# Graph network on one core: PE's turns of x placed ahead of the ranks' total, and one column of every tenth attention group fetched by SyncE

### Which function is being tuned?

```python
h = x @ W1 + b1
e = concat([h[dst], h[src] - h[dst]])
m = relu(relu(e @ W2 + b2) @ W3 + b3)
x = layernorm(x + relu(segment_max(m, dst)))
# twice, with own weights, src and dst with self loops:
h = x @ W
e = leaky_relu((h @ att_src)[src] + (h @ att_dst)[dst], 0.2)
ex = exp(e - segment_max(e, dst)[dst])
alpha = ex / segment_sum(ex, dst)[dst]
out = relu(segment_sum(alpha[:, None] * h[src], dst) + bias)
# at the end: layernorm(x + out)
```

### What was edited?

In the prelude, TensorE's product for the ranks' total goes from ahead of the turns of x to behind the W1 products, and VectorE counts the rows of the first batch ahead of the ranks. The first two groups of Q gathers wait for the batches that they need instead of all. In each layer, for 17 groups (12, 22, ..., 172) SyncE reads the 128 indices of one column, thirteen in each group's turn, and issues one DMA for each row; ScalarE copies the collected column into the ring, and GpSimd gathers seven columns there.

```diff
+        STRIDE = 10
+        STEP = -(-P // STRIDE)
+        singly = [g for g in range(STRIDE + 2, NG1, STRIDE) if g in picks]
...
+        by_dma = [(j0, j1 - (g in picks) - (g in single)) for g, (j0, j1) in enumerate(groups1)]
...
+                def list_singles(i):
+                    at = layer * len(singly) + i
+                    j = groups1[singly[i]][1] - 2
+                    if at >= 2:
+                        sync.wait_ge(ones_landed[at % 2], one_value[at - 2])
+                    sync.dma_start(one_src[:, at % 2, :], t["srcL"][j:j + 1, :]).then_inc(ones_listed[at % 2], 16)
+
+                def load_singles(i, e0):
+                    at = layer * len(singly) + i
+                    if e0 == 0:
+                        sync.wait_ge(ones_listed[at % 2], list_value[at])
+                        if at >= 2:
+                            sync.wait_ge(ones_put, at - 1)
+                    e1 = min(e0 + STEP, P)
+                    _, row = nc.values_load_multi_w_load_instructions(one_src[0:1, at % 2, e0:e1], engines=[sync.engine],
+                                                                      min_val=0, max_val=NP - 1)
+                    for e in range(e0, e1):
+                        sync.dma_start(one_row[e:e + 1, at % 2, :],
+                                       H_table[bass.ds(row[e - e0], 1), :]).then_inc(ones_landed[at % 2], 16)
...
+                list_singles(0)
+                sync.wait_ge(h_stored, 16 * B * (layer + 1))
                 for g, (j0, j1) in enumerate(groups1):
+                    i, step = divmod(g, STRIDE)
+                    if i < len(singly):
+                        load_singles(i, step * STEP)
+                        if step == 1 and i + 1 < len(singly):
+                            list_singles(i + 1)
...
-            pool.wait_ge(rows_counted, B)
-            gather_q(0)
-            gather_q(1)
+            for g in range(2):
+                k_last = min((g + 1) * G, NB) - 1
+                pool.wait_ge(rows_counted, next(b for b, (k0, k1) in enumerate(batches) if k0 <= k_last < k1) + 1)
+                gather_q(g)
...
+                def put_singles(g):
+                    at = layer * len(singly) + single[g]
+                    scalar.wait_ge(summed, layer * L + groups1[g - RING1][1])
+                    scalar.wait_ge(ones_landed[at % 2], one_value[at])
+                    scalar.activation(h_ring[:, g % RING1, G1 - 2, :], one_row[:, at % 2, :], ACT.Copy).then_inc(ones_put, 1)
...
+                        if g + 1 in single and i == 5:
+                            put_singles(g + 1)
...
+            count_rows(0)
             vector.wait_ge(chunks_loaded, 48)
...
+            count_rows(1)
...
-                if q % 4 == 3 and q // 4 < B - 1:
-                    count_rows(q // 4)
+                if q % 6 == 5:
+                    count_rows(2 + q // 6)
...
+                    if g in single:
+                        vector.wait_ge(ones_put, layer * len(singly) + single[g] + 1)
...
-            tensor.wait_ge(total_made, 1)
-            tensor.matmul(ps[3][:, 0:1], lhsT=tri[:, :], rhs=total[:, 0:1], start=True, stop=True).then_inc(total_summed, 1)
-
             for q, k0 in enumerate(range(0, NB, 4)):
...
-            tensor.wait_ge(folded, 2)
-            tensor.wait_ge(pair_made, 3)
+            tensor.wait_ge(rows_made, 1)
             for q, c0 in enumerate(range(0, NP, 512)):
...
+            tensor.wait_ge(total_made, 1)
+            tensor.matmul(ps[0][:, 0:1], lhsT=tri[:, :], rhs=total[:, 0:1], start=True, stop=True).then_inc(total_summed, 1)
             tensor.wait_ge(h_biased, -(-NP // 512))
+            tensor.wait_ge(folded, 2)
+            tensor.wait_ge(pair_made, 3)
```

More of the change, by code:

```diff
@@ L152, in edge_network @@
         ad_first = sb("ad_first", [P, 1])
+        one_src, one_row = sb("one_src", [1, 2, P], I32), sb("one_row", [P, 2, W])
         ps = [ctx.enter_context(nc.psum_tensor(f"ps{i}", [P, 512], F32)) for i in range(8)]
@@ L179, in edge_network @@
         NPICK = len(by_product)
+        STRIDE = 10
+        STEP = -(-P // STRIDE)
+        singly = [g for g in range(STRIDE + 2, NG1, STRIDE) if g in picks]
+        single = {g: i for i, g in enumerate(singly)}
         q_value = totals([g % RING for g in range(NG)], [16 * (j1 - j0) for j0, j1 in groups])
@@ L184, in edge_network @@
         o_value = b_value
-        by_dma = [(j0, j1 - 1 if g in picks else j1) for g, (j0, j1) in enumerate(groups1)]
+        by_dma = [(j0, j1 - (g in picks) - (g in single)) for g, (j0, j1) in enumerate(groups1)]
         h_value = totals([g % RING1 for g in range(NG1)] * 2, [16 * (j1 - j0) for j0, j1 in by_dma] * 2)
@@ L188, in edge_network @@
         row_value = totals([g % 2 for g in by_product] * 2, [16] * (2 * NPICK))
+        one_slots = [i % 2 for i in range(2 * len(singly))]
+        list_value = totals(one_slots, [16] * len(one_slots))
+        one_value = totals(one_slots, [16 * P] * len(one_slots))
         def node_value(b, use):
@@ L212, in edge_network @@
         row_landed = [sem(f"src_row{i}") for i in range(2)]
+        ones_listed, ones_landed = [sem(f"one_src{i}") for i in range(2)], [sem(f"one_row{i}") for i in range(2)]
         tabs_stored, compact_zeroed, p_scattered, ranks_stored = (
@@ L248, in edge_network @@
             sem(n) for n in ("coded", "hot_made", "picked", "row_added", "blocks_put"))
-        scores_made, scores_exped, scaled, summed, mm_made = (
-            sem(n) for n in ("scores_made", "scores_exped", "scaled", "summed", "mm_made"))
+        scores_made, scores_exped, scaled, summed, ones_put = (
+            sem(n) for n in ("scores_made", "scores_exped", "scaled", "summed", "ones_put"))
         skip_made, last_spread, carry_made, carry_exped, state_made, state_turned = (
@@ L661, in vector_program @@
             vector.wait_ge(dve.sem, dve.n)
[L663 to L679, removed]
             vector.wait_ge(w_loaded, 16 * 15)
@@ L692, in count_rows @@
                 vector.tensor_reduce(s["s0"][:, k0:k1], below[:, k0:k1, :], AX_X, ALU.add).then_inc(rows_counted, 1)
+            count_rows(0)
+            vector.wait_ge(chunks_loaded, 48)
+            vector.tensor_tensor(fresh[:, 1:BL], chunk_dst[:, 1:BL], chunk_dst[:, 0:BL - 1], ALU.not_equal).then_inc(dve.up(), 1)
+            vector.tensor_tensor(fresh[:, 0:1], chunk_dst[:, 0:1], before[:, :], ALU.not_equal).then_inc(dve.up(), 1)
+            vector.wait_ge(dve.sem, dve.n)
+            vector.tensor_scalar(pair[:, 1, :], fresh[:, :], -BIG, None, ALU.mult).then_inc(pair_made, 1)
+            vector.tensor_tensor_scan(rank[:, :], ones[:, 0:1].to_broadcast([P, BL]), fresh[:, :], 0.0, ALU.mult, ALU.add).then_inc(dve.up(), 1)
+            vector.wait_ge(dve.sem, dve.n)
+            vector.tensor_copy(total[:, 0:1], rank[:, BL - 1:BL]).then_inc(total_made, 1)
+            vector.wait_ge(total_summed, 1)
+            vector.tensor_tensor(total[:, 1:2], ps[0][:, 0:1], total[:, 0:1], ALU.subtract).then_inc(dve.up(), 1)
+            vector.wait_ge(dve.sem, dve.n)
+            by_chunk = rank[:, :].rearrange("p (c e) -> p c e", e=P)
+            vector.tensor_copy(first_rank[:, :], by_chunk[:, :, 0]).then_inc(dve.up(), 1)
+            vector.wait_ge(dve.sem, dve.n)
+            vector.tensor_tensor(pair[:, 0, :].rearrange("p (c e) -> p c e", e=P), by_chunk,
+                                 first_rank[:, :].unsqueeze(2).to_broadcast([P, CB, P]), ALU.subtract).then_inc(pair_made, 1)
+            vector.tensor_scalar(first_rank_i[:, :], first_rank[:, :], total[:, 1:2], -1.0, ALU.add, ALU.add).then_inc(pair_made, 1)
+            count_rows(1)
             for q, k0 in enumerate(range(0, NB, 2)):
@@ L699, in vector_program @@
                                      bias["b2"][:, :].unsqueeze(1).to_broadcast([P, n, F]), ALU.add).then_inc(p_added, 1)
-                if q % 4 == 3 and q // 4 < B - 1:
-                    count_rows(q // 4)
+                if q % 6 == 5:
+                    count_rows(2 + q // 6)
+            assert NB <= 50 and B == 7
             count_rows(B - 1)
```

### What does the profiler show before the change?

One profiled execution on the slowest core, in us unless ns is written; L12 is line 12 of the kernel. 1 busy time (PEld: TensorE's weight loads), 2 busy tenths in 40 slices (PEclk: granted clock), 3 DMA queues, 4 the chain that ended last, 5 costly groups with the idle time before them and its releaser, 6 DMA issues.

```text
span 7784.9 us, 94525 instructions
## 1 busy us (share of the span) xinstructions
PE 5124.7 (66%) x25906; PEld 3114.6 (40%) x25906; DVE 3722.0 (48%) x10623; ACT 2420.8 (31%) x7395; POOL 4534.1 (58%) x4719
## 2 busy tenths in 40 slices
PE   2477777676777357677776777735777767777771
PEld 2355555555555323333333333322333333333330
DVE  2122222222222346565665666644656656665565
ACT  1111111111111233343343343423333333433333
POOL 5666666666666455555555555556555555555553
PEclk7677777878777678888888888857888888888885
DMA  4466676676666333333333333312333333333332
GB/s 108 123 176 177 175 175 174 176 177 177 174 178 177 85 83 89 88 92 88 87 92 89 87 92 88 91 56 75 91 87 88 92 89 87 91 89 91 89 90 62
DMA packets 779197, 875.07 MB, mean 112 GB/s; under 512 B 128800, under 2 KB 609525, under 8 KB 778670
## 3 DMA queue, kind: packets, MB, share of 16 engines
q1 hardware_dynamic: 622590, 559.81, 25.1%
q0 software_dynamic: 150304, 304.49, 17.5%
q10 hardware_dynamic: 5776, 4.74, 0.2%
HBM read 536.77 MB, written 331.81 MB: 112 GB/s over the span
## 4 chain that ended last, share of the span: by engine, by line
PE 42%; issue 29%; SPq 17%; DVE 5%; another core or an unknown queue 3%; ACT 2%; DMA 1%; POOL 1%; DVEq 0%; POOLq 0%; ACTq 0%
PE ps L1184 40%; SPq L301 8%; SPq L298 7%; SPq L294 1%; DVE ring_b L923 1%; SPq L306 1%; PE ps L1116 1%; DVE ring_a L877 0%; PE ps L1117 0%; PE ps L1127 0%; DVE ring_a L884 0%; PE ps L1162 0%; POOL ring_a L417 0%; DMA work<-P_compact 0%
## 5 line engine op out<-in xcount | busy, mean ns | idle before, releaser
L450 POOL DMA_INDIRECT ring_a<-H_table,src_i x2784 | 2669.3, 959 | 2030.4 <-DVE ring_b L923 1237.1
L1184 PE MATMUL ps<-work,ring_a 128*128 128x390 bf16 x9576 | 1957.3, 362 | 573.8 <-issue 509.9
L391 POOL DMA_INDIRECT ring_a<-Q_table,src_i x1563 | 1497.1, 958 | 898.4 <-issue 419.1
L1184 PE MATMUL ps<-work,ring_b 128*128 128x390 bf16 x7182 | 1463.5, 343 | 793.5 <-issue 788.1
L1184 PEld LDWEIGHTS ps<-work,ring_a 128*128 128x128 bf16 x9576 | 996.2, 106 | 1577.4 <-issue 1025.8
L578 ACT ACTIVATE code<-src_row,code_bias 128x128 int16<-128x128 int32 x2052 | 636.7, 388 | 2611.2 <-DVE ring_b L877 2573.3
L877 DVE TENSOR_TENSOR ring_a<-code,ps 128x896 bf16<-128x896 int16 x1368 | 842.3, 616 | 1253.0 <-remote 1030.3
L792 DVE TENSOR_TENSOR_SCAN work<-tab_flat,work,ps 128x512 f32<-128x512 bf16 x390 | 498.5, 1278 | 1656.9 <-remote 573.2
L1184 PEld LDWEIGHTS ps<-work,ring_b 128*128 128x128 bf16 x7182 | 707.5, 99 | 1423.7 <-issue 996.3
L1116 PE MATMUL ps<-ident,ring_a 128*128 128x128 f32 x3126 | 775.0, 338 | 656.4 <-DMA work<-P_compact 643.3
L923 DVE SCALAR_TENSOR_TENSOR ring_b<-ring_b,gc,ring_a 128x129 f32<-128x129 f32 x3124 | 1090.8, 349 | 143.8 <-issue 67.0
(11 more groups left out here) (236 smaller groups left out, 2226.3 us busy)
## 6 DMA issues: line engine op xcount, KB each, us to landing
run_sum<-ring_b SPq DMA_DIRECT2D x346, 585.0 KB
work<-P_compact SPq DMA_DIRECT2D x1563, 64.0 KB
tab_flat<-rank_rows SPq DMA_DIRECT2D x194, 512.0 KB
run_max<-ring_b SPq DMA_DIRECT2D x194, 512.0 KB
ring_a<-H_table,src_i POOLq DMA_INDIRECT x2784
ring_a<-Q_table,src_i POOLq DMA_INDIRECT x1563
src_row<-in_srcL SPq DMA_DIRECT2D x342, 64.0 KB
H_table<-tab_flat SPq DMA_DIRECT2D x14, 455.0 KB
```

Source lines behind the costliest of these rows:

```text
L391: pool.indirect_dma_start(out=q_ring[:, g % RING, j - j0, :], out_offset=None, in_=Q_table, in_offset=bass.IndirectOffsetOnAxis(ap=srcT_i[ ...
L450: pool.indirect_dma_start(out=h_ring[:, g % RING1, j - j0, :], out_offset=None, in_=H_table, in_offset=bass.IndirectOffsetOnAxis(ap=src_i[ ...
L1184: m = tensor.matmul(ps[g % 2][:, 0:3 * W], lhsT=hot_space[c // 4][:, c % 4, k - k0, :], rhs=split[:, k, :, :].rearrange("p s f -> p (s f)" ...
```

### What were the times without the change?

| what | value |
|---|---|
| three runs, median | 7796.63 us (7793.85 to 7812.07) |
| profiled execution: own time / span | 7786.15 us / 7784.9 us |
| granted TensorE clock, mean | 0.791 |
| busy PE / DVE / ACT / POOL | 66% / 48% / 31% / 58% |
| edge stage, 120 to 2480 us: PE / POOL busy | 1574.55 us / 1509.98 us of 2360 us |
| second attention layer, 5150 to 7600 us: PE / DVE / POOL busy | 1678.36 us / 1432.00 us / 1408.32 us of 2450 us |
| products of the pick, busy and idle before, for 342 groups | 1957.3 + 573.8 + 1463.5 + 793.5 us = 14.0 us a group |
| three stores of group sums that follow each other, issued at | 4002.24, 4014.21, 4022.91 us |

### What was predicted before the run?

The prediction took one chain of work to bound the start and TensorE the attention layers, about 14 us a group. 7797 less 27 for the start, layers about even, gave 7770 us, range 7735 to 8000.

### What happened to the run time?

New time over old: 1.1281, so slower.

| | kernel before | changed kernel |
|---|---|---|
| median | 7795.24 us (8 runs, 7775.78 to 7812.07) | 8799.17 us (8 runs, 8766.11 to 8812.46) |
| ratio | | 1.1281, 95% interval 1.1262 to 1.1301 |
| span of the profiled execution | 7784.9 us | 8799.1 us |
| first scores of the two attention layers at | 2769.3 and 5305.8 us | 2755.5 and 5796.8 us |

The change makes the kernel 12.8% slower. The first scores of the first layer come 13.8 us earlier. From there to the first scores of the second layer it takes 3041.3 us in place of 2536.5, and from those to the end 3002.3 in place of 2479.1: 1028 us more in all, less 13.8, is the 1014 us between the spans.

What follows compares the result with a forecast made beforehand.

Steps and rivals of the forecast that it cites:

- the attention layers about even: Attention layers: TensorE sets the pace, about 14 us a group; SyncE's added time stays below that.
- the size of that turn: SyncE in the attention layers: thirteen rows with their own addresses take about 9 to 12 us a group, below 14.
- the strongest way to the other side: Attention layers: addresses cost SyncE nearer 1.4 us, thirteen take 18 us a group, some 9,100 us; slower overall had chance 0.33.
- SyncE's late stores: Attention layers, if SyncE becomes the bound: its late stores hold VectorE, and the 340 groups come to some 9,100 us.
- The taken-off gathers: Attention layers: taking 34 of 2784 gathers off GpSimd buys at most a few microseconds; scores wait only 24.4 us for rows.
- The start: Ahead of the edge stage: projections start at 52 to 62 us instead of 82; 27 us gained in the sum.
- nothing later gives it back: Behind the projections' earlier start: everything moves up by the same 20 to 30 us and keeps that gain.

### Why was the prediction wrong?

The prediction was 7770 us, in a range of 7735 to 8000: 27 us gained at the start and the attention layers about even. The changed kernel took 8799.17 us, where the kernel before took 7795.24. The times of the other kernels below are from chips on which the kernel before took 7862.26 or 7865.97.

**The main cause is SyncE's turn in each group of the attention layers.** It reads thirteen addresses and issues thirteen one-row DMAs, which takes 13.2 us with no gathers going on and 16.5 us as the kernel runs, where a group of the kernel before takes 13.6 us. The 2.9 us between, over 340 groups, are about the 1,000 us that were lost. SyncE's wait for the running sums fell from 3478.9 us to 13.8 us in equal stretches of 4800 us: it went from mostly idle to the bound. With the fetched columns taken out and the changed start kept, the kernel took 7846.66 us where the kernel before took 7862.26, so the whole loss lies there.

**The step that failed** is the size of that turn. The prediction took it as 9 to 12 us, "below 14", by scaling two spans of the edge stage in which eight rows took 5.35 and 7.09 us. Those spans begin at the first DMA. The reading of the first four addresses lies ahead of it (in the edge stage SyncE's load began at 1508.00, and the first DMA was at 1512.04), and the prediction noted it as not counted, but put nothing in the sum for it. From the load on, the same eight rows took 11.1 us, which scales to 18 us for thirteen. The same trace had the whole price: 2360 us of the edge stage for 1563 windows is about 1.5 us for an address with its DMA. The prediction named this as the strongest way to the other side, 18 us a group and 9,100 us, and gave slower a chance of 0.33; it should have carried the sum, since SyncE kept that pace with 2.2 us of waits in 2160 us of the edge stage. That way came true by another path than it said: not SyncE's late stores but its late index rows held the others (ScalarE waited 3838.2 us for them from 2800 to 8700 us, and the trace has no wait of VectorE's scores for those stores there).

**Why an address costs that much** was not foreseen, though the trace before held a sign of it: on the line that reads the window addresses in the edge stage, a register operation of SyncE took 2 to 1397 ns about a median of 147. While GpSimd issues indirect gathers, and about 2 us behind, many pieces of SyncE's register work take 0.7 us, where the same instruction takes 147 or 18 ns otherwise. With GpSimd's gathers replaced by one plain DMA a group, and all of SyncE's addresses and rows kept, every register instruction ran at its short duration, a group took 13.2 us and the kernel 7615.13 us (before: 7865.97). Eight gathers, which start 1.25 us apart, fill 10 of the 13.6 us of a group, so little quick time is left. That fits what half the rows did: with seven rows in each turn in place of thirteen the kernel still took 8239.39 us, with 249.5 us of SyncE's waits left. And the price isn't a sum of parts: the DMAs alone, from fixed rows, cost 84 us over the kernel before, and the addresses alone 91 (one run each). What the two engines share, the runs don't tell; it stays open. The amount of data isn't it: the plain DMAs moved as much as the gathers of the kernel before (79.83 and 78.82 MB in 2000 us).

The rival that the index row merely comes late because SyncE issues it behind the rows in its turn is refuted: with it issued ahead of them, the kernel took 9104.06 us (one run). That this, 1.158 times the kernel before, is even slower than the changed kernel with 1.128 is only partly explained, by VectorE's wait for the stores (877.8 us in 2500).

The Trainium skill, in "Perfetto Trace Analysis", section "What 'DMA-bound' means", counts the issuing engine's sequencer (the part that issues its instructions) among what can bound a DMA-bound kernel, with a track that is solid DMA slices as its sign. This trace agrees as to the bound (13.8 us of waits left), but SyncE's track is not DMA slices alone: 25% of the chain is the line that reads addresses, 17% the line that issues DMAs.

**The taken-off gathers** bought nothing, as forecast: VectorE's wait for gathered rows was 24.4 us before and 22.1 after.

**The start** went the right way, by less than forecast. The projections were to begin at 52 to 62 us and began at 52.69 in place of 82.45. But "nothing later gives it back" was wrong: from there to the store of the Q table it took 49.5 us (52.69 to 102.19) in place of 27.5 (82.45 to 109.94). In both kernels TensorE idles for most of a stretch that ends at 82 us before and at 91 us after; its longest gap, 8.0 us before and 7.8 after, was released by nothing that the profile shows. Towards the end of the stretch (76 to 82 and 78 to 91 us) the granted clock is 0.5, the lower level of 1.2 GHz. Before, the stretch fell on the W1 products (27 us for them, 13 after); now it falls on the projections. GpSimd's gathers at the start end at 83.6 and 85.8 us, near the end of the stretch, but no run tried whether they are its cause. What was left was 6.9 us at the first gather from Q, 13.8 us at the first scores, and a measured gain of 0.24% (interval 0.11 to 0.38%) with the start alone.

### What carries over to other kernels?

Price work that is moved to a sequencer by the pace that this engine kept over a whole stage, with the reading and checking of addresses counted in, and compare it with the period of the loop that it joins, not with the engine's idle share. An idle sequencer next to an engine that gathers by indirect DMAs is not as free as it looks: look at the longest durations of its small instructions, not only the medians, and at what else runs when they are long. A gain at the start of a chain is only as large as what is left of it at the point where the next stage is released.

### What did the runs show of the hardware that was not expected?

- SyncE's register instructions are slowed while GpSimd issues indirect gathers: a register operation of the line that reads addresses took 3 to 1395 ns about a median of 147 with them, and 147 to 159 ns with plain DMAs in their place, 4326 instructions each time.
- One load of addresses into SyncE's registers took a median of 0.70 us for four of them in the edge stage before, 2.55 us for seven and 3.70 us for thirteen. Without gathers the thirteen still took 3.85 us, so this part is not of the slowing.
